# A fused adaLN and 4-bit feed-forward kernel: new order of the first loads, and one group's differences moved from VectorE to GpSimd

### What is the reference?

```python
w = weights[conditions]                      # 32 samples, 64 x 64 each
h = einsum('bct,bcd->bdt', x, w)             # 2048 tokens of 512
Wg, Wu, Wd = dequant(gate), dequant(up), dequant(down)
gate, up = h @ Wg.T, h @ Wu.T
inter = gelu_tanh(gate) * up
out = x + inter @ Wd.T
```

### What was edited?

The first loads are issued in another order: after the first x pair SyncE issues the gate scales and the conditioning weights of samples 8 and 9 (ScalarE issued these before); the remaining scales and x pairs follow, three of the x pairs behind the packed gate and up codes. The maximum of the scales is taken in three parts, one for each matrix, each behind its own load. VectorE takes the second and the later maxima of h earlier, and ScalarE copies h ahead of the first gate weights. The second group's differences leave VectorE's second unit; GpSimd makes all four in a row in the third unit, ahead of the block's sums, and the lo halves come behind the scaling of the up codes. ScalarE's hi halves of them move to the end of the third unit. For the first group T3 and T4 come behind the rest of the first unit on VectorE.

```diff
+            load_x(nc.sync, 2)
+            load_scales(GATE)
+            sp.wait_ge(who_first_held, 1)
+            for b in (8, 9):
+                load_mix(sp, nc.sync, b)
+            load_x(nc.sync, 0)
+            load_scales(UP)
+            load_scales(DOWN)
+            load_x(nc.sync, 3)
+            load_x(nc.sync, 1)
+            load_packed(nc.sync, 0, GATE)
+            load_x(nc.sync, 4)
+            load_packed(nc.sync, 0, UP)
+            for k in (5, 6, 7):
                 load_x(nc.sync, k)
-            for kind, scale in enumerate((gate_s, up_s, down_s)):
...
+            def second_differences():
...
+                pool.wait_ge(h_scaled_done[1], 4)
+                pool.wait_ge(h_lo_done[0], 6)
+                nc.gpsimd.tensor_tensor(t1, b12, b11, ALU.subtract).then_inc(t_done[1], 1)
+                pool.wait_ge(t_done[1], 1)
+                nc.gpsimd.tensor_tensor(t2, b22, t1, ALU.subtract).then_inc(t_done[1], 1)
+                pool.wait_ge(t_done[1], 2)
+                nc.gpsimd.tensor_tensor(t3, t2, b11, ALU.subtract).then_inc(t_done[1], 1)
+                nc.gpsimd.tensor_tensor(t4, b21, t2, ALU.subtract).then_inc(t_done[1], 1)
...
                     if u == 2:
-                        for which in (T1, T2, T3, T4):
-                            hidden_lo(1, which)
+                        second_differences()
                     sums(i, GATE)
                     weights_lo(i, GATE)
                     scale(i, UP, 0)
                     scale(i, UP, 1)
+                    if u == 2:
+                        for which in (T1, T2, T3, T4):
+                            hidden_lo(1, which)
...
-            for b in range(8, 16):
+            for b in range(10, 16):
                 load_mix(act, nc.scalar, b)
...
+            largest_h(0, 1)
             shift(0, GATE, 0)
             shift(0, GATE, 1)
...
-            differences(0, (T1, T2))
+            first_difference(T1)
+            first_difference(T2)
             inter(0, C12)
-            differences(0, (T3, T4))
+            inter_lo(0, C12)
             inter(0, C22)
-            inter_lo(0, C12)
             inter_lo(0, C22)
+            first_difference(T3)
+            first_difference(T4)
...
             add_down(0, 5)
-            differences(1, (T1, T2))
             add_down(0, 6)
             inter(1, C12)
             turn(1, DOWN, 0)
             inter_lo(1, C12)
-            differences(1, (T3, T4))
             add_down(0, 7)
```

More of the change, by code:

```diff
@@ L185, in build @@
         row_made = sem("row_made")
-        scales_loaded = sem("scales_loaded")
+        scales_loaded = [sem(f"scales_loaded{k}") for k in range(3)]
         least_set = sem("least_set")
@@ L326, in load, with load_scales @@
                 load_packed(nc.sync, i, kind)
-            for k in (2, 0, 3, 1):
-                load_x(nc.sync, k)
-            for kind, scale in enumerate((gate_s, up_s, down_s)):
[L331 to L338, removed]
+            def load_scales(kind):
+                sp.dma_start(all_scales[:, kind, 0:SCALES],
+                             (gate_s, up_s, down_s)[kind].rearrange("(p n) k -> p (n k)", p=P)
+                             ).then_inc(scales_loaded[kind], 16)
+            load_x(nc.sync, 2)
[12 more added lines that the diff above has]
+            for k in (5, 6, 7):
+                load_x(nc.sync, k)
             load_packed(nc.sync, 0, DOWN)
@@ L429, in hidden_lo @@
                                         ALU.subtract).then_inc(h_lo_done[j], 1)
+            def second_differences():
+                b11, b12, b21, b22 = (raw_of(1, b) for b in (B11, B12, B21, B22))
+                t1, t2, t3, t4 = (difference(t) for t in (T1, T2, T3, T4))
+                pool.wait_ge(h_scaled_done[1], 4)
[6 more added lines that the diff above has]
+                nc.gpsimd.tensor_tensor(t4, b21, t2, ALU.subtract).then_inc(t_done[1], 1)
             pool.wait_ge(row_made, 2)
@@ L584, in _ @@
             keep_half(0, 1, 1)
-            weights_hi(0, GATE, 1)
             keep_half(0, 2, 0)
             keep_half(0, 2, 1)
-            weights_hi(0, GATE, 2)
+            weights_hi(0, GATE, 1)
             keep_half(0, 3, 0)
             keep_half(0, 3, 1)
+            weights_hi(0, GATE, 2)
             keep_half(1, 0, 0)
@@ L628, in _ @@
             inter_hi(0, C12)
+            inter_hi(0, C22)
             hidden_hi(0, T3)
             hidden_hi(0, T4)
-            inter_hi(0, C22)
             act.wait_ge(units_ready, 2)
@@ L655, in _ @@
                 gelu(u, C11)
-                if u == 2:
-                    hidden_hi(1, T1)
                 if more and not even:
@@ L662, in _ @@
                 inter_hi(u, C11)
-                if u == 2:
-                    hidden_hi(1, T2)
                 if more and not even:
@@ L673, in _ @@
                 gelu(u, C22)
-                if u == 2:
-                    hidden_hi(1, T3)
                 inter_hi(u, C22)
                 gelu(u, C21)
-                if u == 2:
-                    hidden_hi(1, T4)
                 if more and even:
@@ L689, in _ @@
                     down_hi(i, 1)
+                if u == 2:
+                    hidden_hi(1, T1)
+                    hidden_hi(1, T2)
                 inter_hi(u, C12)
+                if u == 2:
+                    hidden_hi(1, T3)
+                    hidden_hi(1, T4)
         @block.vector
@@ L810, in h_units, with first_difference @@
                                         ALU.mult).then_inc(units_ready, 1)
[L812 to L826, removed]
+            def first_difference(which):
+                b11, b12, b21, b22 = (raw_of(0, b) for b in (B11, B12, B21, B22))
+                t1, t2, t3, t4 = (difference(t) for t in (T1, T2, T3, T4))
+                if which == T1:
+                    dve.wait_ge(h_scaled_done[0], 3)
+                    dve.wait_ge(h_lo_done[0], LATE[B22] + 1)
+                    nc.vector.tensor_tensor(t1, b12, b11, ALU.subtract).then_inc(t_done[0], 1)
+                elif which == T2:
+                    dve.wait_ge(t_done[0], 1)
+                    nc.vector.tensor_tensor(t2, b22, t1, ALU.subtract).then_inc(t_done[0], 1)
+                elif which == T3:
+                    dve.wait_ge(t_done[0], 2)
+                    nc.vector.tensor_tensor(t3, t2, b11, ALU.subtract).then_inc(t_done[0], 1)
+                else:
+                    dve.wait_ge(t_done[0], 2)
+                    dve.wait_ge(h_scaled_done[0], 4)
+                    nc.vector.tensor_tensor(t4, b21, t2, ALU.subtract).then_inc(t_done[0], 1)
             def hidden_lo(j, which):
@@ L863, in add_down @@
                                                ALU.mult, ALU.add).then_inc(acc_done, 1)
-            dve.wait_ge(scales_loaded, 16 * 3)
             dve.wait_ge(least_set, 2)
-            nc.vector.tensor_reduce(w_max[:, :], all_scales, AX.X, ALU.max,
-                                    apply_absolute_value=True).then_inc(w_max_done, 1)
+            for kind in (GATE, UP, DOWN):
+                dve.wait_ge(scales_loaded[kind], 16)
+                nc.vector.tensor_reduce(w_max[:, kind:kind + 1], all_scales[:, kind, :], AX.X, ALU.max,
+                                        apply_absolute_value=True).then_inc(w_max_done, 1)
             largest_h(0, 0)
@@ L887, in _ @@
             turn(0, GATE, 0)
-            largest_h(0, 1)
+            largest_h(0, 2)
             scale(0, GATE, 1)
             turn(0, GATE, 1)
-            largest_h(0, 2)
+            largest_h(0, 3)
+            most_h(0)
             shift(0, UP, 0)
             shift(0, UP, 1)
-            largest_h(0, 3)
-            most_h(0)
             mask(0, UP)
@@ L1136, in _ @@
                     if n == 1 and i == 1:
-                        turn_max(w_max[:, :], 3, w_max_done, 1, w_max_turned)
+                        turn_max(w_max[:, :], 3, w_max_done, 3, w_max_turned)
                     if n == 2 and i == 0:
```

### What does the profiler show before the change?

How to read it: one execution, slowest core, us unless ns; L and a number is a source line. 1 busy time by engine, 2 the same in 40 slices (tenths; PEclk the granted TensorE clock), 3 DMA queues, 4 the chain that set the end, 5 groups by cost and what they waited for, 6 DMA issues and landing times.

```text
span 974.7 us, 12946 instructions
## 1 busy us (share of the span) xinstructions
PE 955.7 (98%) x4516; PEld 447.8 (46%) x4516; DVE 772.2 (79%) x1036; ACT 391.8 (40%) x636; POOL 424.0 (44%) x369
## 2 busy tenths in 40 slices
PE   5999899999999999999999999999999999999998
PEld 5844344444444444444444444444444444444443
DVE  3979798887968878697887869788786978879556
ACT  1583444343343434344343434434343443433421
POOL 5459674351724435172443517244351734436000
PEclk9999999999999999999999999999999999999999
DMA  9300101010010101001010100101010010100013
GB/s 254 44 12 13 20 15 12 12 24 12 12 24 13 12 13 23 12 12 23 13 13 12 24 12 12 21 15 12 12 24 12 12 21 16 12 1 0 1 41 133
DMA packets 143362, 23.93 MB, mean 25 GB/s; under 512 B 138626, under 2 KB 138626, under 8 KB 143298
## 3 DMA queue, kind: packets, MB, share of 16 engines
q1 hardware_dynamic: 142130, 22.57, 13.4%
q0 software_dynamic: 384, 0.39, 0.2%
q10 hardware_dynamic: 784, 0.15, 0.1%
HBM read 18.89 MB, written 4.19 MB: 24 GB/s over the span
## 4 chain that ended last, share of the span: by engine, by line
PE 91%; DVE 3%; POOL 2%; issue 2%; DMA 1%; ACT 1%; ACTq 0%; DVEq 0%; POOLq 0%
PE bank L1062 29%; PE bank L1063 29%; PE bank L1064 29%; PE bank L1046 3%; POOL hidden L428 1%; DMA split<-L_cond_weights 1%; POOL w_lo L409 1%; DVE w_col L770 1%; DVE part L851 1%; DVE split L856 0%; DVE h_full L826 0%; DVE h_full L824 0%; POOL w_row L369 0%; DVE acc L862 0%; DVE part L839 0%
## 5 line engine op out<-in xcount | busy, mean ns | idle before, releaser
L1062 PE MATMUL bank<-hidden,w_hi 128*128 128x512 f16 x888 | 338.2, 381 | 2.7 <-DVE part L851 2.7
L1063 PE MATMUL bank<-hidden,w_hi 128*128 128x512 f16 x888 | 338.1, 381 | 0.0
L1064 PE MATMUL bank<-hidden,w_lo 128*128 128x512 f16 x888 | 337.9, 381 | 0.0
L862 DVE SCALAR_TENSOR_TENSOR acc<-bank,down_unit,acc 128x512 f32<-128x512 f32 x256 | 189.4, 740 | 88.5 <-PE bank L1064 88.5
L1062 PE MATMUL bank<-w_down,split 128*128 128x512 f16 x512 | 194.1, 379 | 2.4 <-DVE acc L862 2.4
L1063 PE MATMUL bank<-w_down,split 128*128 128x512 f16 x512 | 194.1, 379 | 0.0
L1064 PE MATMUL bank<-w_down,split 128*128 128x512 f16 x512 | 194.1, 379 | 0.0
L369 POOL TENSOR_TENSOR w_row<-codes,scale_now 128x512 f32<-128x512 f16 x92 | 108.0, 1195 | 90.9 <-DVE scale_now L744 90.9
L552 ACT ACTIVATE part<-bank 128x512 f32<-128x512 f32 x180 | 103.4, 592 | 105.9 <-PE bank L1064 105.5
L1062 PEld LDWEIGHTS bank<-hidden,w_hi 128*128 128x128 f16 x888 | 87.2, 98 | 109.0 <-DVE part L851 3.2
L1064 PEld LDWEIGHTS bank<-hidden,w_lo 128*128 128x128 f16 x888 | 87.2, 98 | 105.7 <-issue 1.7
(11 more groups left out here) (95 smaller groups left out, 855.3 us busy)
## 6 DMA issues: line engine op xcount, KB each, us to landing
acc<-x SPq DMA_DIRECT2D x8, 512.0 KB, 6.4
packed<-L_ffn_gate_W_packed SPq DMA_DIRECT2D x64, 64.0 KB
packed<-L_ffn_up_W_packed SPq DMA_DIRECT2D x64, 64.0 KB, 2.0
packed<-L_ffn_down_W_packed SPq DMA_DIRECT2D x64, 64.0 KB, 2.3
out<-acc SPq DMA_DIRECT2D x16, 256.0 KB, 2.0
scales<-L_ffn_gate_scales SPq DMA_DIRECT2D x64, 4.0 KB
scales<-L_ffn_up_scales SPq DMA_DIRECT2D x64, 4.0 KB, 2.0
scales<-L_ffn_down_scales SPq DMA_DIRECT2D x64, 4.0 KB, 2.2
```

The lines of the kernel that those rows point to most:

```text
L862: nc.vector.scalar_tensor_tensor(tile, down_bank(k), down_unit[:, u % 2:u % 2 + 1], tile, ALU.mult, ALU.add).then_inc(acc_done, 1)
L1062: nc.tensor.matmul(ps, a_hi, b_hi, start=(opens and n == 0), stop=False, skip_group_check=True)
L1063: nc.tensor.matmul(ps, a_hi, b_lo, start=False, stop=False, skip_group_check=True)
L1064: made = nc.tensor.matmul(ps, a_lo, b_hi_for_lo, start=False, stop=(n == len(terms) - 1), skip_group_check=True)
```

### What were the times without the change?

| what | value |
|---|---|
| median of three runs | 974.41 us (974.33 to 975.88) |
| the profiled execution | 976.54 us, span 974.7 us |
| TensorE busy | 955.7 us, 98% |
| VectorE busy | 772.2 us, 79% |
| ScalarE busy | 391.8 us, 40% |
| GpSimd busy | 424.0 us, 44% |
| mean granted TensorE clock | 0.998 |

### What was expected?

TensorE, busy in 98% of the span, was taken as the bound, so only its waits could be won: 2.4 + 2.66 - 3.3 = 1.8 us, up to 5. Predicted 972.2 us, range 968.8 to 974.8.

### What happened to the run time?

The kernel needs nearly the same time, 0.47% more.

The kernel became slower: the median of five runs is 980.01 us (978.53 to 980.56), against 975.53 us (974.33 to 975.88) for five of the kernel before. The ratio is 1.0047, with a 95% interval from 1.0032 to 1.0061. The profiled execution took 980.13 us (976.54 before), so the two traces, whose spans differ by 3.6 us, may be set against each other.

What follows compares the result with a forecast made beforehand.

Steps and rivals of the forecast that it cites:

- The gain at the start: Before the first matmul: conditioning weights land near 7 us instead of 10.5; 2.4 us of the 3.4 is kept.
- the silent one: First unit: unstated assumption that the 2.4 us from the start passes through; no term for T3 and T4's new place.
- The gain in the third unit: TensorE's wait at 110.64 for a VectorE multiplication goes, as T3 and T4 ahead of it leave; all 2.66 us won.
- The wait in the fourth unit: TensorE comes to T2 at 136.8, its low half from GpSimd near 140.2; a loss of some 3.3 us.
- the forecast's own terms (143.18 less 5.06 and 1): GpSimd's up scaling, begun at 140.66 and taking 2.52, moves up by 5.06 us of shift and some 1 us less waiting.
- its sum of 1.8 us: Whole kernel: net gain from start, third unit and fourth unit, 2.4 + 2.66 - 3.3; up to 5 if GpSimd is quicker.
- The sentence on how it could end on the other side: Slower case, 977 us: early loads gain nothing and GpSimd delivers T2 near 145 us, 3 us late; slower given 0.10.

### Why was the prediction wrong?

The main cause of the slowdown is that two pieces of preparation were put where they end too late for TensorE: the first group's T3 and T4 on VectorE, and the second group's low halves on GpSimd. Each made TensorE wait for over 4 us (4.77 us, of which 2.10 were there before, and 4.17 us, all of it new), and behind each wait it ran at half its clock for some 3 us. With the first group's old order put back alone the kernel took 975.36 us in place of 980.01; with the second group's differences put back alone, 975.78 us; with both put back, 973.28 us, against 975.92 for the kernel before. The loads win 2.6 us, and the two moves together cost some 6.7 us. Beside the new loads each of them alone costs only 2.5 (the first group's) and 2.1 us (the second's): with the second group's differences left on VectorE, the wait in the third unit takes up part of what the first group's order loses (1.0 us of waiting was left of 2.66).

- The gain at the start was forecast as 2.4 us, and was right: TensorE's first product came 2.71 us earlier. The weight blocks were expected near 7 us and ended TensorE's wait at 7.7. With the loads alone 2.6 us stay to the end.
- The step that failed first is the silent one, that this gain would pass through the first unit. The prediction said nothing of the new place of the first group's T3 and T4, although the diff shows it: the same operations on the same engine, in another order, were taken as free. They left time in which VectorE then stood idle (2.71 us), came to stand beside GpSimd's low halves, and rose from 1.77 and 1.74 to 3.14 us each; VectorE's first accumulation came at 78.29 us in place of 78.51, though TensorE was 2.7 us ahead at its first product. In a run with the low halves reordered so that VectorE no longer waited for ScalarE ahead of T3 and T4 (1.06 us less idle), nothing was won: 980.09 us. T3 and T4 ended 1.08 and 1.09 us behind GpSimd's low halves in both kernels, so it is GpSimd's row that they follow.
- The gain in the third unit, from the wait for VectorE that the removed differences caused, was forecast as 2.66 us and was right: TensorE won 2.83 us there.
- The wait in the fourth unit, for the low half of T2, was forecast as 3.3 us and measured as 4.17. It was found by the right argument, that the low halves stand behind the scaling of the up codes (the up scaling). The error is in its terms: T2 was put at 140.2 and came at 144.56. The prediction let GpSimd's row run ahead with TensorE and wait 1 us less; but the block's sums waited 1.65 us for VectorE's transposes and a low half of the weights 1.37 us for a hi half from ScalarE, which stands behind VectorE's sums of TensorE's last products. The up scaling followed without a pause and took 2.98 us and not 2.52. It ended at 140.38 us and not near 136, with TensorE 3.6 us later than forecast too. Part of it is arithmetic: the forecast's own terms (143.18 less 5.06 and 1) put the end of the scaling at 137.1, T2 near 141.3 and the wait near 4.5 us, which would have left about 0.6 us of gain. In four kernels with this order the wait was 4.17 to 4.22 us, wherever TensorE stood: moving the differences alone made the old kernel 3.0 us slower.
- The half-speed matmuls behind long waits were not in the sum. They cost 1.69 and 1.47 us here, and make the waits of 4.77 and 4.17 us worth 6.5 and 5.6.
- By TensorE's place in the two traces: 2.71 us won at the first product, 2.49 given back by the third down tile, 1.69 lost at half speed, 2.83 won in the third unit and 0.46 up to the fourth, 5.79 lost there (4.17 of waiting, 1.47 at half speed), 0.37 won after it: 3.6 us slower in the traces, 4.5 by the medians.
- The forecast itself, 972.2 us, stands 0.4 below what its sum of 1.8 us gives from the 974.41 us of the three executions before it (972.6); five gave 975.53. The sentence on how it could end on the other side, 977 us, had T2 near 145 us, as it came, and no gain left from the loads. The loads did gain, though; it was the first group's order that took this away. So that sentence came near in part for a reason that was not there, and the half-speed matmuls, 3.2 us, are what it lacked.

### What carries over to other kernels?

Order within an engine's row is a change like any other: an operation that moves gets a new neighbour on the engine that it contends with, and its length alone is no guide to its length there. Price a reordering from the row of the other engine, operation by operation. For an operation handed to an idle engine, ask which of its results is wanted first and what stands ahead of it in that engine's row: the same work, put at the idle stretch, was 5.3 us better than where the change had put it. And add to a wait of TensorE of over 4 us what its matmuls lose behind it, here 1.5 to 1.7 us.

### What did the runs show of the hardware that was not expected?

The clock behind a wait is not settled by the wait's length alone. With the first group's order put back, the wait for the accumulation in the first unit was 2.12 us and the granted clock fell to 0.50 behind it:

```profile
75.00:77.00 2.00, 2.00 (x5) 0.50 0.00 0
```

With the new loads alone in the kernel before it was 2.18 us at the same place, and the clock stayed at full:

```profile
75.00:77.00 2.00, 1.90 (x9) 1.00 0.00 0
```

Behind the 2.66 us wait of the kernel before the matmuls started 0.216 us apart, so at full clock too. At the start it differs as well: 17 of the first products' matmuls ran at half speed in the traces before and after, 7 with the loads alone. Executions of one kernel differ with their clock too: of 31 of the kernel before, the 5 with a mean granted clock of 1.000 took 974.35 to 974.51 us, and the 26 with 0.998 took 975.50 to 978.11. A difference of a microsecond or two between single traces of such kernels may therefore be the clock's and not the change's; the medians of several executions are what to go by. What sets the clock's fall behind the shorter waits stays open.
